# The attention stage's loop over six pairs of heads, written out as 48 pairs

## The edit

`pairs` calls `pair` 48 times with plain integers, for all five engines' programs; `NIT` is 48.

```diff
         def pairs(engine, pair):
 
-            for n in range(3):
-                pair(n, n)
-            with engine.Fori(0, NIT // 6 - 1) as j:
-                for i in range(6):
-                    pair(6 * j + 3 + i, (3 + i) % 6)
-            for n in range(NIT - 3, NIT):
+            for n in range(NIT):
                 pair(n, n % 6)
```

## The program it belongs to

```python
x = x + conv(_gn(x), qkv_w, qkv_b, proj_w, proj_b, rel_pos_h, rel_pos_w)      # x: (8, 32, 32, 768)

def conv(x, ...):
    qkv = (x @ qkv_w.T + qkv_b).reshape(B, L, 3, NH, HD).transpose(2, 0, 3, 1, 4)
    q, k, v = qkv[0], qkv[1], qkv[2]
    q5 = q.reshape(B, NH, H, W, HD)
    rel_h_attn = einsum('bnhwc,hkc->bnhwk', q5, rel_h)
    rel_w_attn = einsum('bnhwc,wkc->bnhwk', q5, rel_w)
    bias = (rel_h_attn[..., :, None] + rel_w_attn[..., None, :]).reshape(B, NH, L, L)
    scores = einsum('bnqd,bnkd->bnqk', q, k) * scale + bias
    out = einsum('bnqk,bnkd->bnqd', softmax(scores), v)
    ...
    return out @ proj_w.T + proj_b
```

## The kernel as it stood

| | |
|---|---|
| median of 3 runs | 4151.14 us (4149.6 to 4160.43) |
| profiled execution, its own time | 4161.37 us |
| its span in the trace | 4159.6 us |
| attention, first to last score product | 1297 to 3721 us |
| TensorE busy (PE) | 3902.9 us, 94% |
| VectorE, ScalarE, GpSimd busy | 42%, 44%, 45% |
| instruction fetch, two queues | 126 packets, 2.06 MB; 101 packets, 0.83 MB |

### One profiled run, no edit

The page is one execution under the profiler, slowest core; times in us unless marked ns, Lnnn a source line. Parts: engine busy times, 40 slices in busy tenths (PEclk is TensorE's granted clock), DMA queues, the critical chain, the costliest instruction groups (busy, mean ns, idle before and its releaser), DMA issues. The chain is left out here.

```text
span 4159.6 us, 54531 instructions
## 1 busy us (share of the span) xinstructions
PE 3902.9 (94%) x17552; PEld 2571.1 (62%) x17552; DVE 1749.0 (42%) x2511; ACT 1848.7 (44%) x1902; POOL 1875.6 (45%) x778
## 2 busy tenths in 40 slices
PE   6999999999987999899999899999999899988999
PEld 5889898898973444454444444444444444446887
DVE  5222213212114555455455455455455455543332
ACT  3212112121125666566566666566566566641111
POOL 1000000000004777688687777677777777770000
PEclk9999999999987999999999999999999999998999
DMA  5333423424347777777777777677677777725554
GB/s 200 129 120 121 146 105 133 145 91 146 106 119 170 161 165 168 162 159 168 160 160 167 153 165 163 147 164 164 150 163 163 155 165 164 158 72 194 192 190 156
DMA packets 522587, 632.09 MB, mean 152 GB/s; under 512 B 291772, under 2 KB 344380, under 8 KB 516600
## 3 DMA queue, kind: packets, MB, share of 16 engines
q1 hardware_dynamic: 500928, 603.39, 56.0%
q10 hardware_dynamic: 21432, 25.81, 2.3%
HBM read 362.48 MB, written 277.59 MB: 154 GB/s over the span
## 5 line engine op out<-in xcount | busy, mean ns | idle before, releaser
L706 POOL TENSOR_TENSOR prob_sum<-prob_sum,prob 128x1024 f32<-128x1024 f32 x576 | 1360.3, 2385 | 381.2 <-ACT prob L800 381.1
L854 DVE TENSOR_REDUCE half_max<-aux 128x1 f32<-128x512 f32 x1504 | 1014.1, 688 | 756.2 <-PE aux L985 753.0
L800 ACT ACTIVATE prob<-ps_s 128x1024 f32<-128x1024 f32 x768 | 776.4, 1025 | 815.1 <-PE ps_s L1023 786.7
L1037 PE MATMUL ps_o<-prob,v 128*64 128x512 f32 x3072 | 761.2, 614 | 17.4 <-issue 17.4
L985 PE MATMUL aux<-shared 128*128 128x512 f32 x1504 | 656.9, 450 | 117.8 <-DVE half_max L854 75.6
L671 POOL MEMSET offs<- 128x128 f32 x1 | 0.2, 205 | 1197.8 <-POOLq L67 1197.8
L985 PEld LDWEIGHTS aux<-shared 128*128 128x128 f32 x1504 | 284.8, 194 | 360.7 <-DVE half_max L854 211.7
L1023 PE MATMUL ps_s<-q_pair,k_crossed 128*128 128x512 f32 x1536 | 496.3, 405 | 0.0
L1023 PE MATMUL ps_s<-q_biased,k_biased 128*128 128x512 f32 x1536 | 491.0, 401 | 0.0
L347 PE MATMUL ps_qkv<-x_hi,w_hi 128*128 128x512 f32 x1152 | 449.8, 390 | 10.2 <-issue 9.2
L347 PE MATMUL ps_qkv<-x_hi,w_lo 128*128 128x512 f32 x1152 | 449.0, 390 | 0.0
(11 more groups left out here) (83 smaller groups left out, 4323.7 us busy)
## 6 DMA issues: line engine op xcount, KB each, us to landing
q_hi_d<-out_slots SPq DMA_DIRECT2D x96, 256.0 KB, 2.1
q_lo_d<-out_slots SPq DMA_DIRECT2D x96, 256.0 KB, 2.3
k_hi_d<-out_slots SPq DMA_DIRECT2D x96, 256.0 KB, 2.1
k_lo_d<-out_slots SPq DMA_DIRECT2D x96, 256.0 KB, 2.3
v_d<-out_slots SPq DMA_DIRECT2D x128, 192.0 KB, 2.0
q_pair<-q_hi_d SPq DMA_DIRECT2D x48, 512.0 KB, 5.0
q_pair<-q_lo_d SPq DMA_DIRECT2D x48, 512.0 KB, 6.6
shared<-q_hi_d SPq DMA_DIRECT2D x48, 512.0 KB, 15.6
```

What stands on the lines that cost most here:

```text
L706: nc.gpsimd.tensor_tensor(prob_sum[:, e, :], prob_sum[:, e, :], prob[:, e, kb % SLOTS, :], ALU.add).then_inc(sums[e], 1)
L800: nc.scalar.activation(prob[:, e, kb % SLOTS, :], ps_s[:, e, :], ACT.Exp).then_inc(exp_done, 1)
L854: nc.vector.reduce_max(half_max[:, t:t + 1], aux[:, BANK[t] * HALF:(BANK[t] + 1) * HALF], AX_X).then_inc(max_done, 1)
L1037: mm = nc.tensor.matmul(ps_o[own[e], cols], v[s][:, kb, own[e]], prob[:, e, kb % SLOTS, cols], start=(kb == 0), stop=(kb == KB - 1))
```

## On the chip

Run time went down by 1.8%.

| | before | after |
|---|---|---|
| median | 4150.86 us (4149.6 to 4160.43, 4 runs) | 4079.97 us (4077.26 to 4081.56, 4 runs) |
| span of the profiled execution | 4159.6 us | 4075.4 us |
| instructions in the trace | 54531 | 48128 |

The ratio is 0.9824, with a 95% interval of 0.9807 to 0.9841: 71 us less. The forecast was 4101 us (4086 to 4120), so the direction was right and the size too small. The two profiled executions lie 84 us apart, since the one of before was about 10 us above its median; differences read from the traces are to be compared with 84, not with 71.

The account below looks back on a forecast made before the run. TensorE was taken to set the attention stage's pace. Waits of 43 us plus 14 us of clock, less 7 us given back, made 50 us: 4151 - 50 = 4101 us, between 4086 and 4120.

Parts of the forecast that it names:

- the pauses: TensorE's waits for "issue" at the attention loop's six back edges, 25.5 + 17.4 = 42.9 us, leave the path.
- straight code costs nothing: Pairs written out before and after the loop show no wait for issue, so fetching straight code should cost nothing new.
- strongest counter-case: Instruction fetch stalls straight code, 4.4 us every three pairs: 70 us against 50 gained, about 4171 us; slower given 0.02.
- clock and give-back at the jumps: Around back-edge pauses: some 14 us gained from TensorE's lowered clock, 7 us given back for returning row-maxima waits.
- the missing term: Register values in waits and addresses were named as removed by the change, but got no time in the sum.
- 0.91 to 1.00 elsewhere: TensorE's granted clock away from back-edge pauses, mostly; against it three pauses had 0.81, 0.76 and 0.91.

## Afterwards

### Why the prediction was too small

**The cause of the gain.** The kernel went from 4150.9 to 4080.0 us for two reasons. The larger one, about 40 us, is TensorE's own jump back at the end of each pass of six pairs: with TensorE alone written out, and the other four engines looping as before, both pauses of each back edge were gone and the kernel took 4109.6 us, 0.9903 of before. The smaller one, about 30 us, is that in the loop the semaphore counts and addresses are values in registers, which have to be worked out pair by pair: with a loop that ran only twice over 18 pairs, so one jump instead of six, the kernel still took 4114.2 us, 34 us more than with constants, of which the jump explains about 4. The jumps of the other engines are not a third cause: with TensorE alone written out they lengthened their six steps by some 2 us in all.

**Right: the pauses.** The prediction took 25.5 + 17.4 = 42.9 us of waits in which no data was missing from the trace, laid them to the back edges, and all of them are gone. The trace shows what ran in them: in each of the twelve pauses ended a fetch of 16 KB of TensorE's instructions that had taken 1.0 to 2.0 us, and TensorE went on 1.5 to 2.1 us later. The Trainium skill, "Runtime: NRT & Kernel Launch", section "Instruction fetch mechanics", says that fetching ahead is sequential and that a taken branch out of the fetched pages makes the engine wait for a DMA. The two pauses per jump in TensorE's program (on average 4.3 and 2.9 us) agree with it.

**Right: straight code costs nothing.** The strongest counter-case was that more distinct code would stall the straight stretch. (It called the code seven times as much; with 48 pairs written out instead of 12 it is four times.) There is no wait for issue on TensorE in the attention stage of the changed kernel, and the bytes on the two instruction queues went down, from 2.06 + 0.83 to 1.67 + 0.59 MB.

**Nearly right: clock and give-back at the jumps.** Clock loss around the jumps was put at 14 us and 7 us were given back for waits that would return, which made 50 us with the pauses. The six steps with a back edge took 57.79 us before and 49.52 us after, 50 us together; but 0.96 us of each is what the ordinary steps lost as well, so the jumps are some 44 us in the traces. In these six steps the clock stood at its lower level for 44 us before and 7 us after; at half speed that is an estimated 19 us, not 14. The ordinary wait was missing in all six before and came to 11 us in them after, not 7. The two errors nearly cancel. In medians the jumps are nearer 40 us, and in the kernel whose loop ran only twice the single jump made its step only 3.6 us longer, so their cost is not a constant.

**Wrong: the ordinary pairs were given no term.** The prediction named the register values among the things that the change removes, but put them at nothing in the sum, without a reason. This is the step that failed: with 44 us in the traces and about 40 in medians for the jumps, the missing term is the error. The 37 ordinary steps fell from 50.08 to 49.12 us, 36 us in the trace, and in medians the register values are worth about 30 us. One instruction of this arithmetic is short, 35 ns on average on ScalarE and 41 ns on VectorE, but there are many: 1646 and 1927 of them (ALU_OP) before, 253 and 324 after.

They show in a wait that was there in every pair. ScalarE stores the softmax denominators and loads them back in another shape, VectorE's reciprocal of them stands ahead of row maxima for which TensorE waits, and that round trip ends 0.5 us later when the counts are in registers (reciprocal at 31.05 instead of 30.53 us into the step). TensorE's wait is 1.97 instead of 1.61 us in the same 37 steps. That is only 0.36 us a pair, 13 us in all.

The rest is mostly the clock: behind these waits TensorE's granted clock fell from 2.4 to 1.2 GHz in 20 of 37 ordinary steps before and in 7 of the same 37 after, and a step with a fall was 1.6 us longer. 13 falls fewer are some 21 us. Together that is 34 of the 36 us, with a small overlap, since a wait with a fall behind it was also 0.2 us longer (2.06 against 1.87 us before). The number of falls varies much from one execution to the next, so this split holds for these two traces only, and the one of before, with a mean granted clock of 0.972, is at the low end of what this kernel showed (0.972 to 0.979). But the direction holds in every execution without TensorE's six jumps: the mean granted clock was 0.975 to 0.979 with the loop on all engines run twice or with TensorE alone written out (eight executions), and 0.981 to 0.985 with constants everywhere (twelve). That the length of the wait matters is seen over the traces of all eight kernels that were run: behind waits under 1.5 us the clock fell in 3 of 80 ordinary steps, from 1.5 to 2.1 us in 54 of 176, and from 2.1 us up in 54 of 75. No experiment changed the wait alone.

The prediction had the clue in hand: it wrote "0.91 to 1.00 elsewhere" for the clock, and used it as the level to compare with instead of asking which pairs had 0.91 and why.

**Which engine delays the round trip.** ScalarE itself is not late: it issues the store at 16.91 us into the step before and 16.93 after, and the load 0.02 us after the store has landed. What moves is the landing, 25.36 us before and 24.73 after. Nor does ScalarE's exponential hold the load: with the load moved ahead of it, the load started at the same point of the step, 25.33 us, and the kernel took 4141.6 us, 0.9979 of before. SyncE, which issues the large transfers, is about half of the loss: with SyncE alone in the loop the kernel took 4096.4 us, 16 us more than with constants everywhere, and the wait was 1.89 us. Yet the store then landed at 24.86 us, only 0.13 us later than with constants, and the reciprocal started at 30.79 us, half of its delay. So the small store is what takes longer with register values, 8.45 us from issue to landing against 7.80; by what way SyncE and the other engines lengthen it stays open.

### What to carry to other kernels

Read a loop's cost in two places: at the back edge, and in the iterations between. An idle time of the bottleneck engine marked "issue", as often as the loop has jumps, is the first; for the second, compare the length of ordinary iterations with the same iterations written out, and look at which wait ends them. When a pause recurs in every iteration and the clock falls behind some of them, a few tenths of a microsecond more or less in the pause are worth far more than themselves, here 0.36 us of wait against about 1 us of step.

### What was not expected of the hardware

- Near-identical programs differ by their falls of the clock. Two kernels whose traces hold 48131 and 48143 instructions, both with constants, had 2 and 14 falls in 43 steps and spans of 4062.3 and 4084.3 us. The length of the wait alone does not decide: in the kernel before, a wait of 2.40 us had no fall behind it and one of 1.34 us had one. The Trainium skill, "TensorE: Matmul & The Clock Gate", Part 1, says that the gate's activity window runs freely, so that the same kernel has a different number of slow matmuls at its start from run to run. The traces here show differences of the same kind in the middle of a run; the window itself is in no trace here.
- A loop over a single value was built with constants (a matter of how the program is built, not of the chip): 48143 instructions, where the loop over seven had 54531. As a way to keep register values without jumps it is of no use.
- The pause at a back edge varied with the shape of the loop: 3.8 to 4.5 us and then 2.3 to 3.2 us in each of six jumps over six pairs, but 3.4 us and no second one in the single jump over 18 pairs, where one fetch of 16 KB fell into the pause and the second pause of the others was missing.
